# Attention steps that carry the feed-forward matmuls in pairs

**Profile.** The page is one execution under the profiler, slowest core; times in us unless marked ns, Lnnn a source line. Parts: engine busy times, 40 slices in busy tenths (PEclk is TensorE's granted clock), DMA queues, the critical chain, the costliest instruction groups (busy, mean ns, idle before and its releaser), DMA issues.

```text
span 1408.0 us, 19344 instructions; the slowest of 8 cores (1391.2 to 1408.0 us)
## 1 busy us (share of the span) xinstructions
PE 1253.5 (89%) x6272; PEld 450.0 (32%) x6272; DVE 702.8 (50%) x886; ACT 485.9 (35%) x640; POOL 217.7 (15%) x409
## 2 busy tenths in 40 slices
PE   0688882987999999898999999898899999999999
PEld 0222220322333333232333333232233333343444
DVE  0466631346565555665655565665565641254321
ACT  1355440322433332243444432353344444321110
POOL 1014020000223211110111111010111111122321
PEclk9799995555979999898999999798999999999999
DMA  9329996000649632421323332221132233435555
GB/s 208 84 74 107 112 125 148 5 4 2 122 82 170 157 91 84 151 69 54 92 84 84 84 128 76 61 69 46 53 91 69 70 111 106 115 112 146 146 143 142
DMA packets 54046, 136.41 MB, mean 97 GB/s; under 512 B 17280, under 2 KB 19456, under 8 KB 52672
## 3 DMA queue, kind: packets, MB, share of 16 engines
q0 software_dynamic: 33360, 107.77, 35.4%
q1 hardware_dynamic: 20592, 27.41, 6.1%
HBM read 149.49 MB, written 29.36 MB: 127 GB/s over the span
## 4 chain that ended last, share of the span: by engine, by line
PE 79%; DVE 9%; issue 5%; DMA 3%; ACT 2%; SPq 1%; DVEq 0%; ACTq 0%
PE ps L623 24%; PE ps L636 12%; PE ps L530 7%; PE ps L571 7%; PE ps L574 6%; PE ps L549 6%; PE ps L601 4%; DVE mpart L852 3%; PE ps L501 2%; PE ps L536 2%; PE ps L555 2%; DMA mrow<-mneg 2%; PE ps L472 2%; DVE cen L898 1%; PE ps L612 1%
## 5 line engine op out<-in xcount | busy, mean ns | idle before, releaser
L852 DVE TENSOR_REDUCE mpart<-ps 128x2 f32<-128x1024 f32 (+2 forms) x320 | 340.8, 1065 | 345.6 <-PE ps L530 185.9
L739 ACT ACTIVATE Pt<-ps 128x1024 bf16<-128x1024 f32 (+1 forms) x320 | 286.2, 895 | 526.4 <-PE ps L549 274.7
L623 PE MATMUL ps<-xn,ring 128*128 128x512 bf16 x1536 | 367.9, 382 | 4.5 <-DVE xn L900 2.9
L446 POOL DMA_DIRECT2D ring<-wscr x320 | 173.3, 542 | 1023.8 <-PE ps L623 459.1
L623 PEld LDWEIGHTS ps<-xn,ring 128*128 128x128 bf16 x1536 | 137.9, 98 | 186.1 <-issue 51.6
L636 PE MATMUL ps<-h,ring 128*128 128x512 bf16 x768 | 187.7, 392 | 4.6 <-DVE h L908 4.6
L530 PE MATMUL ps<-K,Q 33*128 33x512 bf16 (+3 forms) x640 | 126.5, 390 | 37.4 <-DVE mpart L852 35.1
L549 PE MATMUL ps<-Q,K 33*128 33x512 bf16 (+3 forms) x640 | 127.5, 386 | 28.5 <-DMA Q<-mrow 21.5
L571 PE MATMUL ps<-Pt,V 128*64 128x512 bf16 (+3 forms) x640 | 130.0, 403 | 0.0
L574 PE MATMUL ps<-Pt,densel_sb 128*32 128x512 bf16 (+3 forms) x640 | 124.5, 386 | 0.0
L903 DVE SCALAR_TENSOR_TENSOR actg<-th,ps 128x512 f32<-128x512 f32 x96 | 66.0, 687 | 102.9 <-ACT th L771 102.6
(11 more groups left out here) (72 smaller groups left out, 738.5 us busy)
## 6 DMA issues: line engine op xcount, KB each, us to landing
ring<-wscr POOLq DMA_DIRECT2D x320, 256.0 KB, 2.9
xf<-xT SPq DMA_DIRECT2D x8, 1024.0 KB, 7.6
resid<-xT SPq DMA_DIRECT2D x32, 256.0 KB, 7.1
out<-resid SPq DMA_DIRECT2D x32, 256.0 KB, 4.1
wscr<-wgT POOLq DMA_DIRECT2D x24, 256.0 KB, 43.1
wscr<-wuT POOLq DMA_DIRECT2D x24, 256.0 KB, 44.7
wscr<-wdT POOLq DMA_DIRECT2D x24, 256.0 KB, 9.6
wv_sb<-wvT POOLq DMA_DIRECT2D x2, 1024.0 KB, 26.5
```

The costliest lines, as they stand in the source:

```text
L446: e.dma_start(out=ring[t % RING], in_=wscr[src]).then_inc(ld_ring[t % RING], 16)
L623: mm = e.matmul(fb, ring[t % RING][:, k * 128:(k + 1) * 128], xn2[k], start=(k == 0), stop=(k == 7))
L739: e.activation(Pt[n % 2].rearrange("p (a t) -> p a t", a=2)[:, :, off:512], S_PS.rearrange("p (a t) -> p a t", a=2)[:, :, off:512], AF.Exp ...
L852: e.reduce_max(mpart[G % 2].rearrange("p (a x) -> p a x", a=2)[:, :, qt * 4 + rd:qt * 4 + rd + 1], A_PS.rearrange("p (a t) -> p a t", a=2) ...
```

**Starting point.**

- median of 3 runs: 1434.76 us (1408.37, 1434.76, 1458.33)
- the profiled execution, its own time: 1409.56 us
- its span: 1408.0 us, slowest of 8 cores (1391.2 to 1408.0)
- PE busy: 1253.5 us, 89%, 6272 matmuls
- DVE busy: 702.8 us, 50%
- ACT busy: 485.9 us, 35%
- mean granted clock of core 3: 0.909
- chain that ended last: PE 79%, DVE 9%, issue 5%, DMA 3%, ACT 2%

**Reference program.**

```python
x = x + attn(layernorm(x)); x = x + ffn(layernorm(x))      # x: 8 x 2048 x 1024, float32
# attn, 16 heads, per head r1 = 4 and r2 = 8:
logits = (q1 @ k1.T) * (q2 @ k2.T) * SCALE                 # causal mask, then softmax
out = softmax(logits) @ v ; return out @ Wo.T + bo
# ffn, hidden 3072, integer weights / 127:
h = silu(x @ wg.T) * (x @ wu.T) ; return h @ wd.T
```

**Patch.** The number of steps is rounded down to an even one before the units are dealt out. `share(c, n + 1) - share(c, n)` is then zero for an even step `n`, and the units of two steps for an odd one. The order of the feed-forward work, its total, and the attention work of each step stay as they are; the orders on ScalarE, VectorE and the store queue follow by way of `done_in`.

```diff
 def share(c, n):
 
+
     total = sum(u for (_, _, _, _, u) in SECTIONS[c])
-    return total * n // NS[c + 1]
+    return total * (n - n % 2) // NS[c + 1]
```

**Estimate beforehand.** TensorE was taken to bound the kernel from 400 to 1100 us; added waits of 67 us, less discounts, left about 40 us over a base between an undisturbed run and the median: 1465 us, range 1430 to 1505.

**After the run.** Run time went up by 10.1%.

| | before | after |
|---|---|---|
| median | 1421.57 us (4 runs) | 1549.36 us (4 runs, 1547.82 to 1551.47) |
| ratio | 1 | 1.1015 (95% interval 1.0994 to 1.1036) |
| profiled execution / its span | 1409.56 / 1408.0 us | 1548.07 / 1546.5 us |
| PE busy | 1253.5 us (89%) | 1292.8 us (84%) |
| DVE / ACT busy | 702.8 / 485.9 us | 708.8 / 487.8 us |

The changed kernel is 10% slower.

What follows compares the result with a forecast made beforehand.

Steps and rivals of the forecast that it cites:

- The waits of one middle pair: Middle pairs of steps: 0.26 us wait for the exponential plus 0.17 for the reduction, 0.43 each; 72 pairs make 31 us.
- The first pairs of each head pair: Maxima follow the scores directly, so the reduction's wait is 0.83 us instead of 0.17; 24 pairs at 1.1 make 26 us.
- The pairs on the diagonal: 48 pairs of steps on the diagonal, with shorter exponentials: about 0.2 us each, 10 us together.
- The discounts: Taken off: some 8 us for steps without share or maxima, 10 for waits already present, 8 to 10 for fewer changes.
- gross sum of 67 us: Added waits over 144 pairs of steps: 26 us in first, 31 in middle and 10 in diagonal pairs.
- The saving at the changes of kind: Fewer changes between attention and feed-forward matmuls on TensorE: 8 to 10 us taken off.
- The clock: Any fall of the granted clock would add to the path of about 40 us; no size given.
- The strongest way to the other side: Queues smooth the exponential's wait and each pair saves 0.1 us at two changes of shape: level, near 1430 us.

**Why the prediction was wrong.**

The forecast was 1465 us: 40 us on top of a base of 1425 us, which lay between one run of the kernel before and the median of three. It took 1549 us, 10% above the kernel before (ratio 1.1015, 1.0994 to 1.1036), whose own level is 1407 to 1410 us. So 40 us of growth were forecast and some 140 came. The direction and the way the waits arise were right, the size was not, and the clock, which is a third of it, had no term.

**The main cause.** The even step has no feed-forward matmuls behind which TensorE could wait for the exponential (1.02 us) and the reduction (1.23 us). Its waits for the two grew from 24 to 110 us in chunks 1 to 3, the steps that carry feed-forward work. With them TensorE's granted clock fell there from 0.95 to 0.91, which made the same matmuls some 46 us longer. With both answers shortened (the exponential of one head of two, the reduction over half of the columns), and the bursts of twice the length left in, the kernel took 1437 us; the same shortening in the kernel before brought only some 25 us. With half a share left in the even step it took 1431 us.

**The waits of one middle pair: the sum a little small, the split wrong.** A pair is an even step and the odd one behind it; a middle pair is neither the first of its head pair nor on the diagonal. For one of these 0.26 us for the exponential and 0.17 for the reduction were forecast. In the trace TensorE starts 0.15 us after the end of the exponential, which the sum had left out; the pair looked at (from 1161.35 us) idles 0.34 us for it, and by then little is left of the reduction's wait: the next maxima start 0.14 us after its end. All 72 middle pairs together gave 36.4 us of additional waits where 31 had been put down, 31 of them for the exponential.

**The first pairs of each head pair: right in total, by luck.** 26 us were put down, and they grew by 25.6 us (11.0 to 36.6). But the forecast had 0.26 us of each for the exponential and 0.83 for the reduction, 6 and 20 us; what was added is 14 and 12 us.

**The pairs on the diagonal: mis-sized.** In the last four steps of a head pair the causal mask makes scores and weighing narrower. These pairs were put at 0.2 us each, 10 us together, because their exponentials are shorter. They grew by 24.6 us. A narrow step is shorter on TensorE as well, so it covers less, while the reduction beside it, which belongs to another head pair, often keeps its full 1.23 us: 0.57 us of wait in the last pair of a diagonal.

**The discounts: the step that failed first.** From a gross sum of 67 us, 27 were taken off: for steps that are the same in both forms, for waits that were there already, and for fewer changes between attention and feed-forward matmuls. The waits for the two answers grew by 86.5 us net of those of before, so nothing was to be taken off, and all idle time grew by 91 (core 5, 40.5 to 131.2 us). The saving at the changes of kind is absent: with the time at the lower clock counted at half, TensorE's work in chunks 1 to 3 is 807 us before (846.1 less half of 78) and 811 us after (895.8 less half of 169).

**The clock: named, but not priced, and the largest term of the miss.** The prediction said that a fall of the granted clock would add to the loss and gave no term for it. TensorE's busy time grew by 50 us, 46 of them by the clock, more than the whole net forecast. The trace before had a warning in it (window, length, TensorE's busy time and matmuls, and behind the other engines the granted clock):

```profile
700.00:800.00 100.00, 100.00 (x562) 36.82 (x561) 55.96 (x66) 40.67 (x52) 16.36 (x31) 1.00 0.31 86
800.00:900.00 100.00, 94.02 (x516) 33.46 (x514) 60.70 (x64) 34.25 (x42) 14.21 (x27) 1.00 0.35 104
900.00:1000.00 100.00, 91.23 (x440) 28.55 (x438) 57.44 (x70) 38.84 (x47) 8.59 (x16) 0.83 0.16 49
```

From 700 to 800 us TensorE was busy throughout at a clock of 1.00, from 900 to 1000 us it was busy for 91.2 us at 0.83; the row between, 94.0 us at 1.00, shows that idle time alone doesn't tell. The Trainium skill, "TensorE: Matmul & The Clock Gate", "A second HAM failure mode: psum-queue depth-cycling", describes frequent micro-idles between groups of matmuls that keep the clock swinging between its two levels; the trace agrees in outline, with 33 falls instead of 7 on the slowest cores.

That the shortened answers brought most of the clock back is shown: with both shortened TensorE's busy time was 851 to 859 us, with the reduction alone 857 to 860, against 891 to 898 in the changed kernel. What sets off a fall stays open: with the reduction alone shortened 91 us stayed idle beside a clock of 0.94, whereas 34 us of idle time filled with multiplications by zero left 92 to 93 us idle and the clock at 0.91 to 0.93.

**What the miss is made of.** Growth forecast 40 us; discounts 27, diagonal 15, middle pairs 5, TensorE's longer busy time 50, other idle time 4: together 141.

**The strongest way to the other side** was that saved changes between kinds of matmuls would level the waits, at 1430 us. That saving did not come about: the work was 807 us before and 811 after.

**What to carry to other kernels.**

Filler work hides a round trip only if it stands in each gap: give every step at least the matmuls that the slowest answer needs, and deal out only what is left over as it suits. Price the steps with the narrowest tiles by themselves, since cover and answer don't shrink together. Where a sum brings many short idle pieces, give the granted clock a term of its own, and do not trust the name of a wait alone: taking the exponential's wait away merely handed 36 of its 39 us to the reduction.

**What the runs showed of the hardware.**

- The clock's share of the loss did not follow the idle time. In chunks 1 to 3, on the cores with all matmul records, an idle time of 131 to 132 us (changed kernel) went with a clock of 0.90 to 0.91 and 91 to 92 us (reduction over half of the columns) with 0.94, but 92 to 93 us (gaps filled with multiplications by zero) with 0.91 to 0.93.
- The 141 matmuls of 512 columns that were put into gaps made the kernel no longer: 34 us more of busy time in those chunks at the same ratio (1.1004 against 1.1015).
- TensorE's waiting matmul started 0.15 us after the end of the exponential and 0.14 us after the end of the reduction.
- A pair of matmuls of 512 columns on half the array each takes 0.32 to 0.33 us to the next group at a granted clock of 1.00, with a share behind it or without: gathering the pairs of two steps saved nothing to speak of.
